# Sliced feed-forward: another order of work on three engines

## The edit

VectorE does `tokens` right behind `tokens_norm`, and both halves of `shifted` behind that and the residual add. TensorE does `tokensT` ahead of `pairsT`, and `mixed` ahead of `attended`. ScalarE copies the transposed tokens ahead of the transposed pairs, does the second copy of transposed weights ahead of `exp` of half 0, `exp` of half 1 behind the copy of `f_u`, and the copy of `f_vw` last. No instruction is added or taken away, and no wait is taken away.

```diff
--- before.py
+++ after.py
@@ -1261,11 +1261,13 @@
                 out(*x)
             if exists(z[0], 0):
                 weightsT(*z, 0)
+            if exists(z[0], 0):
+                tokensT(*z)
             if exists(y[0], 0):
                 pairsT(*y)
             if exists(z[0], 0):
-                tokensT(*z)
                 weightsT(*z, 1)
+                mixed(*z)
             if exists(y[0], 0):
                 if not exists(z[0], 0):
                     pe.wait_ge(f_tk_r, y[2])
@@ -1273,7 +1275,6 @@
             if isinstance(i, int) and i == N2 and not l:
                 stage4_pe(pe, range(2))
             if exists(z[0], 0):
-                mixed(*z)
                 values(*z, exists(a[0], 0))
             if exists(b[0], 0):
                 rows(*b)
@@ -1311,26 +1312,27 @@
                 nc.scalar.activation(f_le[yl], f_le[yl], ACT.Exp).then_inc(f_e_r, 1)
             if not l and exists(i, -2):
                 square(act, i + (LN[2] - 1), i * 4 - 8, 4, 0)
-            if exists(a[0], 0):
-                exp(*a, 0)
             if exists(zi, 0):
                 weightsT(zl, z, 0)
+                act.wait_ge(f_tt_r, z)
+                nc.scalar.copy(f_tT[zl], T(1, 2)).then_inc(f_tT_r, 1)
             if exists(yi, 0):
                 act.wait_ge(f_et_r, y)
                 nc.scalar.copy(f_ET[yl], T(1, 3)).then_inc(f_ET_r, 1)
             if exists(zi, 0):
-                act.wait_ge(f_tt_r, z)
-                nc.scalar.copy(f_tT[zl], T(1, 2)).then_inc(f_tT_r, 1)
+                weightsT(zl, z, 1)
+            if exists(a[0], 0):
+                exp(*a, 0)
+            if exists(zi, 0):
+                act.wait_ge(f_u_r, z)
+                nc.scalar.copy(f_u[zl], T(1, 2)).then_inc(f_uc_r, 1)
             if exists(a[0], 0):
                 exp(*a, 1)
+            if exists(b[0], 0):
+                rowsT(*b)
             if exists(zi, 0):
-                weightsT(zl, z, 1)
-                act.wait_ge(f_u_r, z)
-                nc.scalar.copy(f_u[zl], T(1, 2)).then_inc(f_uc_r, 1)
                 act.wait_ge(f_vw_r, z)
                 nc.scalar.copy(f_vw[zl].rearrange("p (s x y) -> p s x y", s=2, y=72)[:, :, :, 0:64], row_halves(0, 0)).then_inc(f_vwc_r, 1)
-            if exists(b[0], 0):
-                rowsT(*b)
             if isinstance(i, int) and i == N2:
                 stage4_act(act, range(l, l + 1))
         if start == 0:
@@ -1403,16 +1405,15 @@
                 pairs_shifted(*y)
             if exists(a[0], 0):
                 maxima(*a)
-                shifted(*a, 0)
             if exists(z[0], 0):
                 tokens_norm(*z)
+                tokens(*z)
             if exists(xi, 0):
                 v.wait_ge(f_ot_r, x)
                 hp = h[:, bass.ds(xi * 4 + 2 * xl, 2), :]
                 nc.vector.tensor_tensor(hp, hp, T(1, 3)[:, 0:128].rearrange("p (b c) -> p b c", c=C), ALU.add).then_inc(f_h_r, 1)
-            if exists(z[0], 0):
-                tokens(*z)
             if exists(a[0], 0):
+                shifted(*a, 0)
                 shifted(*a, 1)
             if not l and exists(i, -2):
                 variance(v, i + (LN[2] - 1), i * 4 - 8, 4, 0)
```

## What the kernel has to compute

```python
fx_mid = (x @ W_fx + b_fx).reshape(B, N, H, D).transpose(0, 2, 1, 3)
x_mid = (x @ W_x + b_x).reshape(B, N, H, D).transpose(0, 2, 1, 3)
slice_weights = softmax((x_mid @ W_slice + b_slice) / temp, axis=-1)
slice_norm = slice_weights.sum(axis=2)
slice_token = einsum('bhnc,bhng->bhgc', fx_mid, slice_weights)
slice_token = slice_token / (slice_norm[..., None] + 1e-05)
q, k, v = slice_token @ W_q, slice_token @ W_k, slice_token @ W_v
attn = softmax(einsum('bhgc,bhkc->bhgk', q, k) * SCALE, axis=-1)
out_slice = einsum('bhgk,bhkc->bhgc', attn, v)
out_x = einsum('bhgc,bhng->bhnc', out_slice, slice_weights)
return out_x.transpose(0, 2, 1, 3).reshape(B, N, INNER) @ W_out + b_out
```

## Where the time went without the edit

| what | us |
|---|---|
| time, median of three runs | 1173.85 |
| the profiled execution's own time | 1174.21 |
| its span in the profile | 1172.4 |
| TensorE busy | 1101.2 (94%) |
| VectorE busy | 866.5 (74%) |
| ScalarE busy | 744.0 (63%) |
| GpSimd busy | 624.6 (53%) |
| the pairs' maximum of the sliced feed-forward (L1387, one per job), first and last start | 431.5 and 699.4 |
| idle of VectorE ahead of it, 32 times | 15.4 |

### One profiled run, no edit

How to read it: one execution, slowest core, us unless ns; L and a number is a source line. 1 busy time by engine, 2 the same in 40 slices (tenths; PEclk the granted TensorE clock), 3 DMA queues, 4 the chain that set the end, 5 groups by cost and what they waited for, 6 DMA issues and landing times.

```text
span 1172.4 us, 44120 instructions
## 1 busy us (share of the span) xinstructions
PE 1101.2 (94%) x16710; PEld 753.4 (64%) x16710; DVE 866.5 (74%) x3148; ACT 744.0 (63%) x2429; POOL 624.6 (53%) x939
## 2 busy tenths in 40 slices
PE   6988979999999979999999999999999999999997
PEld 3346855555555557777777776777777764566665
DVE  5984678999999978989999975555555556766663
ACT  0126869999999945666666655555555556645453
POOL 6012458888888744666666664333333333255545
PEclk9998999999999999999999999999999999899999
DMA  7000000000000000000000000000000000000000
GB/s 248 1 1 1 2 2 2 0 0 0 0 0 0 1 2 4 1 0 0 0 0 0 0 2 2 2 2 2 3 2 2 2 2 0 1 11 20 9 18 20
DMA packets 10865, 10.67 MB, mean 9 GB/s; under 512 B 9233, under 2 KB 9873, under 8 KB 10641
## 3 DMA queue, kind: packets, MB, share of 16 engines
q1 hardware_dynamic: 10768, 9.35, 2.7%
HBM read 7.25 MB, written 2.10 MB: 8 GB/s over the span
## 4 chain that ended last, share of the span: by engine, by line
PE 56%; ACT 21%; DVE 13%; issue 7%; POOL 1%; DMA 0%; SPq 0%; ACTq 0%; DVEq 0%; POOLq 0%
ACT big L789 15%; PE bank L1535 9%; PE bank L1892 5%; PE bank L1910 5%; PE bank L1530 5%; DVE big L1351 3%; PE bank L1518 3%; PE bank L159 3%; PE bank L1199 2%; PE bank L1660 2%; PE bank L1220 2%; PE bank L1240 2%; DVE big L1387 2%; PE bank L1230 2%; PE bank L1191 2%
## 5 line engine op out<-in xcount | busy, mean ns | idle before, releaser
L789 ACT ACTIVATE big<-big 128x128 f32<-128x128 f32 x512 | 211.6, 550 | 2.6 <-DVE big L842 2.5
L789 ACT ACTIVATION_READ_ACCUMULATOR big<-big 128x1 f32 x512 | 164.8, 349 | 0.0
L620 POOL TENSOR_TENSOR big<-big 128x512 f32<-128x512 f32 x128 | 132.9, 1042 | 44.0 <-DVE big L831 42.9
L1628 POOL TENSOR_TENSOR big<-g_a,g_b 64x64 f32<-64x64 f32 x128 | 45.6, 357 | 158.7 <-DVE g_a L1618 158.7
L842 DVE CUSTOM_DVE_ANT_0 big<-bank,cst 128x128 f32<-128x128 f32 x512 | 117.9, 287 | 3.0 <-issue 2.9
L1071 POOL TENSOR_TENSOR big<-big 128x512 f32<-128x512 f32 x64 | 66.7, 1043 | 92.0 <-DVE big L1367 92.0
L1609 DVE TENSOR_TENSOR_SCAN g_t<-g_zero_r,bank 128x128 f32<-128x128 f32 x128 | 53.8, 421 | 83.1 <-ACT g_zero_r L1582 83.1
L1582 ACT ACTIVATE g_zero_r<-bank,g_bias 128x64 f32<-128x64 f32 x128 | 40.8, 319 | 88.4 <-PE bank L1535 88.4
L738 PEld LDWEIGHTS bank<-cst,big 128*128 128x128 f32 x512 | 55.8, 141 | 63.6 <-POOL big L620 24.5
L1953 ACT ACTIVATE big<-bank 128x512 f32<-128x512 f32 x128 | 66.1, 602 | 45.4 <-PE bank L1892 45.4
L1822 POOL TENSOR_TENSOR big<-big 128x512 f32<-128x512 f32 x48 | 60.9, 1269 | 63.5 <-DVE big L2029 61.0
(11 more groups left out here) (272 smaller groups left out, 3087.5 us busy)
## 6 DMA issues: line engine op xcount, KB each, us to landing
cst<-consts_dram SPq DMA_DIRECT2D x1, 3364.5 KB, 14.5
out_dram<-h SPq DMA_DIRECT2D x8, 256.0 KB, 2.6
big<-x_dram SPq DMA_DIRECT2D x3, 512.0 KB, 5.9
cst<-consts_dram SPq DMA_DIRECT2D x3, 256.0 KB
big<-x_dram SPq DMA_DIRECT2D x1, 513.0 KB, 4.1
big<-consts_dram SPq DMA_DIRECT2D x4, 96.0 KB, 2.1
cst<-consts_dram SPq DMA_DIRECT2D x4, 48.0 KB, 2.0
g_ih_exchanged<-consts_dram SPq DMA_DIRECT2D x2, 96.0 KB, 7.4
```

Source lines behind the costliest of these rows:

```text
L620: nc.gpsimd.tensor_tensor(P, P, a_rs[t % 4].unsqueeze(2).to_broadcast([128, 4, 128]), ALU.mult).then_inc(a_n_r, 1)
L789: m = nc.scalar.activation(P, P, ACT.Exp, bias=a_mx[tb % 4][:, k:k + 1], scale=-1.0, accum_out=a_sm[tb % 4][:, k:k + 1])
```

## Measured

The kernel now needs 0.87% more time.

The changed kernel takes 1183.73 us, the median of seven runs (1181.16 to 1185.32), against 1173.85 us before (1169.64 to 1176.1): a ratio of 1.0087, with a 95% interval of 1.0072 to 1.0103. It is slower by about 10 us, where 26 us were forecast.

The account below looks back on a forecast made before the run. The prediction took a ring across engines, about 9.6 us against a slot of 8.65 to 8.75, to bound the kernel. 30 times 0.9 us, or 27 us, more gave 1200 us, between 1187 and 1208.

Parts of the forecast that it names:

- The direction: Whole kernel: slower, given chance 0.92, against 0.05 for within 0.5% and 0.03 for faster.
- the ring: Maximum, scaling, transposes, copy, exponential, sums, next maximum: about 9.6 us against 8.65 to 8.75, the delay repeating each slot.
- three groups of transposes and one copy: Between scaling and exponential: three transpose groups, each like the 0.66 us one, ending near 532.4, then a 0.58 us copy.
- maximum to token transposes: VectorE to TensorE: from the maximum at 526.81, scaling ends near 530.5 and token transposes start near 530.6; 3.79 us.
- token transposes to row sum: Transposes from 530.6 to near 532.4, copy 0.58, exponential 0.63, row sum at 533.65; 3.05 us.
- row sum to next maximum: VectorE's rest of the slot, about 2.7 us, ends at 536.35; next maximum near 536.4; 2.75 us.
- The gain on TensorE: Token transposes start near 530.6, after scaling that ends near 530.5; TensorE gains 0.1 to 0.2 us a slot.

## Afterwards

### Why the prediction was right in its ring and wrong in its size

**The cause.** The kernel is slower because on ScalarE the exponential of half 0 stands behind the second copy of transposed weights. This closes a ring across three engines: pairs' maximum, token scaling, transposes, copies, exponential, row sums, next maximum, 8.99 us a slot against 8.64, over 31 slots 10.8 us. A slot is the time from one pairs' maximum to the next. With this exponential put back ahead of that copy, and everything else of the change kept, the kernel takes 1174.3 us, a ratio of 1.0008 (0.9991 to 1.0024) to the kernel before. The late exponentials alone in the kernel before, which takes 1173.4 us beside it, make it 1195.2 us.

**The direction and the ring: right, but for one stretch of its path.** The prediction had the kernel slower by a ring from the pairs' maximum through token scaling, transposes, copy, exponential and row sums to the next maximum, and the chain of waits after the change goes round that ring. The row sum on VectorE now waits for the exponential, 1.15 and 0.52 us in two slots in turn, where it waited for it once in the whole stage before (0.5 us). Between the scaling and the exponential the prediction counted three groups of transposes and one copy; the chain goes through one group of transposes and three copies. The two ways differ by about 0.03 us there, so this was no part of the miss.

**The length of the ring: the step that failed.** The prediction closed the ring at about 9.6 us and so 0.9 us a slot and 27 us in all; it measured 8.99 on average, 0.35 us a slot and 10.8 us in all. Its three terms beside two slots of the changed kernel's trace, one after the other (they begin at 532.67 and 541.59 us):

| part of the ring, start to start, us | forecast | slot from 532.67 | slot from 541.59 |
|---|---|---|---|
| maximum to token transposes | 3.79 | 3.64 | 3.59 |
| token transposes to row sum | 3.05 | 2.81 | 2.82 |
| row sum to next maximum | 2.75 | 2.47 | 2.75 |
| sum | 9.59 | 8.92 | 9.16 |

The first two terms were too long in both slots, the middle one most (0.24 and 0.23 us, the first 0.15 and 0.20). The first had the scaling start about 3.0 us after the maximum, and it starts 2.89 and 2.84 us after it. The middle one was added up from durations, with too little overlap for the transposes and none for the copy, though the instructions start before the profile has the one ahead of them end: the transposes start 0.49 and 0.44 us apart (536.31, 536.80, 537.24) and have 0.60 to 0.66 us in the profile, which models their ends; the copies of 0.59 us start 0.48 us apart (537.48, 537.96); and the exponential starts 0.47 us into a copy of 0.60 us. From the first transposes to the copy it had 1.80 us where 1.65 were measured, and from the copy to the exponential 0.58 us where 0.47 were. The last term has the same fault in part: it let the maximum begin after the end of the last reciprocal, which lasts 0.20 us, where the maximum at 541.59 begins 0.12 us after that reciprocal's start. The rest of its 0.28 us: VectorE's steps from the row sum to that reciprocal took 0.29 us less than before (2.35 against 2.64 us), of which the forecast took 0.14 us off, and 0.05 us are rounding. In the other slot VectorE idles 0.19 us ahead of the maximum, and so that term came out as forecast by errors that cancel, which is luck. The Trainium skill, Perfetto Trace Analysis, section "Per-instruction lifecycle: what the profiler-reported window actually captures", says that for VectorE and ScalarE the reported window ends with the acknowledgement of the write, while the next instruction may begin to prefetch once execution is over. The trace agrees: start-to-start distances are 0.08 us shorter than the durations on VectorE (0.61 against 0.69) and 0.11 us on ScalarE (0.48 against 0.59) where the next instruction does not need the result of the one ahead of it.

**Why so small an error counted so much.** The ring was overestimated by 0.6 us in 9, some 7%. But what the kernel pays is the ring less the slot that it replaces: 9.6 less 8.7 was forecast, 8.99 less 8.64 measured. The difference of two near lengths came out at 0.35 instead of 0.9 us.

**The gain on TensorE: not realised.** Token transposes earlier were to give TensorE 0.1 to 0.2 us a slot. The scaling does start sooner, 2.9 us after the maximum instead of 3.8. But with the exponential put back the slot is 8.65 us, what it was: in every second slot VectorE's own list takes 8.80 us, without a wait at the row sum, and in the others the ring still closes in 8.58 us with a wait of 0.67 us for the exponential. The prediction called VectorE nearly as full as TensorE, but set no limit to the gain by it. What the rest of the change does is to shorten the ring that the exponential makes: with the late exponentials alone the slot is 9.34 us, with the whole change 8.99. In a slot of the same kind the first transposes start 3.90 us after the maximum in the one and 3.59 us in the other, which is nearly all of the difference between those two slots (9.48 and 9.16 us). Which of VectorE's, TensorE's and ScalarE's new orders brings how much was not run apart.

**What was not foreseen and cost nothing.** The change also puts the copy of the values' product (`f_vw`) last on ScalarE, and this makes TensorE wait 0.3 to 0.4 us ahead of each next logits. With that copy moved ahead of the rows' copy, the waits of these matmuls fell from 11.0 to 0.5 us and the kernel stayed at 1184.7 us, beside 1183.7. With the exponential put back as well it took 1174.34 us, against 1174.33 us with the exponential alone.

### What to carry to other kernels

In a software pipeline of several engines, sum each ring through the order of the lists, not each engine's busy time: here late exponentials of 0.64 us cost about twice what the rest of the reorder brought back (21.8 and 11.4 us). Sum a ring from start to start as the trace shows the same steps back to back, never from durations, and give its length a range; the price is a difference of two lengths, so a few per cent of the ring is most of the answer. Before a wait on the busiest engine is called a cost, ask whether it lies on the ring that sets the slot; a wait that only moves when it is removed does not. That the chain runs through it is not enough where two rings are about equally long: with the exponential put back the chain ran through the late copy of `f_vw`, and removing that wait changed nothing.

### What the runs showed of the hardware

At 128x512, back-to-back work overlaps by about 0.08 us an instruction on VectorE (0.69 us long, the next starts after 0.61) and by 0.11 us on ScalarE (0.59 and 0.48). Where the next instruction needs the result, VectorE shows no overlap: the subtraction behind the maximum of 0.69 us starts 0.72 us after it.

The gap ahead of the pairs' maximum differs between the two slots of one loop body. In the changed kernel VectorE idles 0.19 to 0.20 us ahead of it 12 times, put down to issue:
```profile
460.31 0.69 DVE L1389 TENSOR_REDUCE big<-bank 128x8 f32<-128x512 f32 x1
...
478.40 0.69 DVE L1389 TENSOR_REDUCE big<-bank 128x8 f32<-128x512 f32 x1 [0.20 <-issue]
```
The loop runs its body of two slots 13 times. The 12 gaps stand ahead of every second maximum from 478.40 to 677.33 us, where the second to the thirteenth body begin, and the maximum at 460.31, where the first body begins, has none. That the gap comes from the turn of the loop is argued from these places; no run here took the loop away.
